# Layernorm with chunked attention and a low-rank feed-forward on eight cores: the prologue reordered, and the work at the end split differently

**Trace summary.** How to read it: one execution, slowest core, us unless ns; L and a number is a source line. 1 busy time by engine, 2 the same in 40 slices (tenths; PEclk the granted TensorE clock), 3 DMA queues, 4 the chain that set the end, 5 groups by cost and what they waited for, 6 DMA issues and landing times.

```text
span 1696.2 us, 32998 instructions; the slowest of 8 cores (1692.7 to 1696.2 us)
## 1 busy us (share of the span) xinstructions
PE 1634.7 (96%) x9936; PEld 769.5 (45%) x9936; DVE 895.6 (53%) x1701; ACT 959.8 (57%) x3009; POOL 478.1 (28%) x346
## 2 busy tenths in 40 slices
PE   4989999999999999999999999999999999999986
PEld 1434444444444444444444444444444444444433
DVE  3145535363554636455463654646466474664565
ACT  2524565656556565655656566665655656556663
POOL 2003223222222312323232322323232332333333
PEclk9989999999999999999999999999999999999998
DMA  9972524436263443624335352443525334251424
GB/s 179 186 180 54 137 78 109 122 75 166 46 138 95 98 128 79 166 41 125 107 94 137 73 141 66 107 124 72 168 39 129 102 89 143 65 136 29 109 66 109
DMA packets 290392, 182.59 MB, mean 108 GB/s; under 512 B 263600, under 2 KB 263600, under 8 KB 288688
## 3 DMA queue, kind: packets, MB, share of 16 engines
q1 hardware_dynamic: 287056, 162.66, 38.7%
q0 software_dynamic: 3168, 17.83, 5.7%
HBM read 95.51 MB, written 33.55 MB: 76 GB/s over the span
## 4 chain that ended last, share of the span: by engine, by line
PE 78%; ACT 9%; DVE 7%; issue 4%; DMA 1%; DVEq 0%; ACTq 0%; POOL 0%; POOLq 0%
PE B L434 20%; PE B L561 13%; PE B L573 12%; PE B L531 12%; PE B L446 9%; ACT Ex L939 6%; PE B L535 3%; PE B L422 2%; DVE negm L775 2%; PE B L514 2%; PE B L476 2%; PE B L507 1%; ACT L939 1%; PE B L493 1%; DVE z L800 1%
## 5 line engine op out<-in xcount | busy, mean ns | idle before, releaser
L939 ACT ACTIVATE Ex<-B,negm 128x128 bf16<-128x128 f32 x992 | 354.5, 382 | 391.4 <-DVE negm L775 391.3
L379 POOL TENSOR_TENSOR Ex<-Ex,rz 128x1024 bf16<-128x1024 bf16 x124 | 235.1, 1896 | 879.9 <-DVE rz L798 875.0
L919 ACT ACTIVATE H_rot<-B,small 128x512 bf16<-128x512 f32 x480 | 326.9, 689 | 162.9 <-PE B L561 162.3
L561 PE MATMUL B<-P_fm,V 128*128 128x512 bf16 x1024 | 297.4, 379 | 1.1 <-DVE P_fm L738 1.1
L573 PE MATMUL B<-H_rot,U 128*128 128x512 bf16 x960 | 278.2, 379 | 0.9 <-ACT H_rot L919 0.9
L531 PE MATMUL B<-wo,attn 128*128 128x512 bf16 x1024 | 246.8, 385 | 14.8 <-DVE attn L807 10.1
L446 PE MATMUL B<-wv,xn_fm 128*128 128x512 bf16 x1024 | 240.8, 379 | 0.0
L434 PE MATMUL B<-xn_fm,wq 128*128 128x512 bf16 x1024 | 235.8, 382 | 3.6 <-ACT q_fm L926 2.2
L434 PE MATMUL B<-xn_fm,wk 128*128 128x512 bf16 x1024 | 230.9, 379 | 0.0
L392 POOL TENSOR_TENSOR out_st<-out_st,bob 128x1024 f32<-128x1024 f32 x64 | 149.4, 2350 | 284.5 <-DMA out_st<-L_attn_hidden_states 280.6
L939 ACT ACTIVATION_READ_ACCUMULATOR Ex<-B,negm 128x1 f32 x992 | 219.3, 221 | 0.0
(11 more groups left out here) (79 smaller groups left out, 1568.3 us busy)
## 6 DMA issues: line engine op xcount, KB each, us to landing
out_st<-L_attn_hidden_states SPq DMA_DIRECT2D x64, 512.0 KB, 4.3
out<-out_st SPq DMA_DIRECT2D x64, 512.0 KB, 3.2
x_ring<-L_attn_hidden_states SPq DMA_DIRECT2D x56, 512.0 KB, 8.5
x_ring<-L_attn_hidden_states POOLq DMA_DIRECT2D x8, 512.0 KB, 17.3
V<-L_ffn_V POOLq DMA_DIRECT2D x2, 1024.0 KB, 24.4
U<-L_ffn_U POOLq DMA_DIRECT2D x2, 1024.0 KB, 30.3
wq<-L_attn_wq POOLq DMA_DIRECT2D x2, 1024.0 KB, 32.3
wk<-L_attn_wk POOLq DMA_DIRECT2D x2, 1024.0 KB, 44.1
```

The costliest lines, as they stand in the source:

```text
L379: gp.tensor_tensor(e, e, rz1[:, 8 * (n % 2):8 * (n % 2) + 8].unsqueeze(2) .to_broadcast([128, 8, 128]), ALU.mult).then_inc(p_norm, 1)
L561: mm = pe.matmul(out[:], V1[:, (g * 2 + rc) * 128:(g * 2 + rc + 1) * 128], P_fm[:, rc * 512:(rc + 1) * 512], start=(rc == 0), stop=(rc == 1))
L919: ac.activation(h_of(i, g), B[b][:], AF.Gelu_apprx_tanh, bias=b1_f[:, g:g + 1]).then_inc(read[b], 1)
L939: ex = ac.activation(ex_of(n)[:, (4 * r + p) * 128:(4 * r + p + 1) * 128], B[S_EVEN + r][:, p * 128:(p + 1) * 128], AF.Exp, bias=negm[:, o ...
```

**Old kernel.**

| | before |
|---|---|
| time, median of 3 runs (lowest, highest) | 1726.04 us (1696.96, 1981.01) |
| profiled execution: time, span of the slowest core | 1697.98 us, 1696.2 us |
| granted TensorE clock, mean of each core | 0.990 to 0.992 |
| TensorE / weight load / VectorE / ScalarE / GpSimd busy | 96% / 45% / 53% / 57% / 28% |

**Computes.**

```python
xn = layernorm(x)                                  # no affine part, eps 1e-5
q, k, v = (xn @ w.T + b for each of the three)     # 16 heads of 64, chunks of 128 rows
intra = softmax(q k^T / 8) v                       # inside a chunk
inter = softmax(q k_mean^T / 8, chunks j <= c) v_mean   # means of k and v of each chunk
attn = (intra + inter) @ wo.T + bo
ffn = (gelu((xn @ U1) @ V1 + b1) @ U2) @ V2 + b2   # rank 256, width 4096
out = x + attn + ffn
```

**Modification.** In the prologue ScalarE computes the inverse deviation of each tile by itself, a first `Ln` on the constant eps comes before any data, the turned tiles go alternately through banks TB and AVB, and ScalarE copies them out, into `q_fm[1]`, which serves as the first super-chunk's normalised input. The first tile of x is loaded on SyncE's queue. Tiles 4 to 7 are normalised and turned amid the last four key projections; the value means and scores of step 0 move behind the next super-chunk's first projection. The loads of tiles 8 to 11 and of the first residual tiles are put between the first transposing DMAs. In the last super-chunk ScalarE takes the `av` copies, and VectorE's `inverses` is split so that the maxima of a step come before the second half (`inverse2`) of the step before. The diff, cut:

```diff
     for st in range(4):
-        fill(("xnt", st), TB)
+        fill(("xnt", st), AVB if st % 2 else TB)
...
+    xn_first = q_fm[1]
...
+    def xn_of(i):
+        return xn_fm if i else xn_first
...
# SyncE
+            sp.dma_start(out=x_tile(0), in_=x_h[0:128, :]).then_inc(d_x[0], 16)
             sp.dma_start(out=ident_b[:], in_=identb_c.ap()).then_inc(d_cst, 16)
...
-            for u in range(3):
-                load_res(u)
...
-                for t in range(4 * i + 8, 4 * i + 12):
-                    load_x(t)
+                    for t in range(4 * i + 8, 4 * i + 12):
+                        load_x(t)
                 for s in range(8):
                     turn(8 * i + s)
+                    if i == 0 and s < 2:
+                        load_x(8 + 2 * s)
+                        load_x(9 + 2 * s)
+                        load_res(s)
+                    elif i == 0 and s == 2:
+                        load_res(2)
# GpSimd
-            for t in range(4):
+            for t in range(1, 4):
                 gp.dma_start(out=x_tile(t),
# TensorE
                     if more and s == 0:
...
                         qk(i + 1, 0)
-                    if n:
-                        scores(n)
-                        scores2(n)
+                    if n == 0:
+                        value_means(0)
+                    scores(n)
+                    scores2(n)
...
             for j in range(16):
                 qk(0, j)
+                if j >= 12 and nsc > 1:
+                    xn_turn(j - 8)
             for s in range(8):
                 value(0, s)
-            value_means(0)
-            scores(0)
-            scores2(0)
-            if nsc > 1:
-                for t in range(4, 8):
-                    xn_turn(t)
# VectorE
             def inverses(n):
-                c = n // 2
+                inverse(n)
+                inverse2(n)
+
+            def inverse(n):
                 sl = slice(8 * (n % 2), 8 * (n % 2) + 8)
                 for r in range(2):
                     ve.wait_ge(*read_of(("s", n, r)))
...
                 ve.reciprocal(rz1[:, sl], z1[:, sl]).then_inc(v_rz, 1)
+
+            def inverse2(n):
+                c = n // 2
                 ve.wait_ge(s_exp2, n + 1)
...
+            ln_stats(0)
-            for t in range(4):
+            for t in range(1, 4):
                 ln_stats(t)
+                ln_apply(t - 1)
+            ln_apply(3)
...
-            normed(0)
...
                 for t in range(4, 8):
                     ln_stats(t)
+                normed(4)
             k_means(0)
...
-            maxima(0)
-            shift2(0)
-            if nsc > 1:
-                normed(4)
...
                     n = 8 * i + s
+                    maxima(n)
+                    if not more:
+                        if s:
+                            inverse2(n - 1)
+                        if s in (2, 4):
+                            q_out(i, s // 2 - 1)
+                        if s >= 5:
+                            o_out(i, (s - 5) // 2, (s - 5) % 2)
+                        shift2(n)
+                        inverse(n)
+                        continue
...
# ScalarE
+            def av_out(n):
+                cc, hf = n % 8 // 2, n % 2
+                ac.wait_ge(*full_of(("av", n)))
+                ac.activation(attn[cc % 2][:, hf * 512:hf * 512 + 512], B[AVB][:],
+                              AF.Copy).then_inc(read[AVB], 1)
...
+            def xnt_out(t):
+                ac.wait_ge(*full_of(("xnt", t)))
+                cols, b = turned(t)
+                ac.activation(cols, bf(b).rearrange("p (a b) -> p a b", a=8),
+                              AF.Copy).then_inc(read[b], 1)
...
+            def inverse_std_of(t):
+                ac.wait_ge(v_stat, t + 1)
+                ac.activation(rstd[:, t:t + 1], mv[:, 2 * t + 1:2 * t + 2], AF.Ln,
+                              bias=eps[:]).then_inc(s_own, 1)
+                ac.wait_ge(s_own, t + 1)
+                ac.activation(rstd[:, t:t + 1], rstd[:, t:t + 1], AF.Exp,
+                              scale=-0.5).then_inc(s_rstd, 1)
...
-            inverse_std(0)
+            ac.wait_ge(v_eps, 1)
+            ac.activation(warm[:], eps[:], AF.Ln)
+            inverse_std_of(0)
+            inverse_std_of(1)
+            xnt_out(0)
+            inverse_std_of(2)
+            xnt_out(1)
+            inverse_std_of(3)
+            xnt_out(2)
+            xnt_out(3)
+            ac.activation(warm[:], eps[:], AF.Gelu_apprx_tanh)
...
             for j in range(16):
                 qk_out(0, j)
-            if nsc > 1:
-                inverse_std(1)
+                if j == 9 and nsc > 1:
+                    inverse_std(1)
...
+                    if not more and s >= 2:
+                        av_out(n - 2)
+            av_out(8 * nsc - 2)
+            av_out(8 * nsc - 1)
```

More of the change, by code:

```diff
@@ L72, in attention @@
                 fill(("qk", i + 1, 0))
-            if n:
-                score_fills(n)
+            if n == 0:
+                fill(("vm", 0), AVB)
+            score_fills(n)
             if more and s:
@@ L104, in bank_table @@
         fill(("qk", 0, j))
+        if j >= 12 and nsc > 1:
+            fill(("xnt", j - 8), AVB if j % 2 else TB)
     for s in range(8):
         fill(("v", 0, s))
-    fill(("vm", 0), AVB)
-    score_fills(0)
-    if nsc > 1:
-        for st in range(4):
-            fill(("xnt", 4 + st), TB)
     for i in range(nsc):
@@ L183, in build_nc @@
     eps = sb("eps", [128, 1], F32)
+    warm = sb("warm", [128, 1], F32)
     ksum = sb("ksum", [128, 32], F32)
@@ L207, in build_nc @@
     v_bv, v_bob = sem("v_bv"), sem("v_bob")
+    v_eps = sem("v_eps")
     v_stat, v_xn, v_km, v_max, v_rz, v_rz2, v_own = (
@@ L240, in st_tile, with turned @@
         return out_st[:, (u % RR) * 1024:(u % RR + 1) * 1024]
+    def xn_of(i):
+        return xn_fm if i else xn_first
+    def turned(t):
+        cols = xn_of(t // 4)[:].rearrange("p (ec f) -> p ec f", ec=8)
+        b = bank[("xnt", t)][0]
+        return cols[:, :, t % 4 * 128:t % 4 * 128 + 128], b
     last = 8 * (nsc - 1)
@@ L412, in xn_turn @@
                 for ec in range(8):
-                    mm = pe.transpose(bf(TB)[:, ec * 128:(ec + 1) * 128],
+                    mm = pe.transpose(bf(turned(t)[1])[:, ec * 128:(ec + 1) * 128],
                                       xn_tm[:, (t % 2) * 1024 + ec * 128:
                                             (t % 2) * 1024 + ec * 128 + 128], ident_b[:])
-                mm.then_inc(full[TB], 1)
+                mm.then_inc(full_of(key)[0], 1)
             def low_rank(i, rc):
@@ L422, in low_rank @@
                     mm = pe.matmul(out[:], U1[:, (rc * 8 + dc) * 128:(rc * 8 + dc + 1) * 128],
-                                   xn_fm[:, dc * 512:(dc + 1) * 512],
+                                   xn_of(i)[:, dc * 512:(dc + 1) * 512],
                                    start=(dc == 0), stop=(dc == 7))
@@ L434, in qk @@
                     mm = pe.matmul(out[:], w[:, (fc * 8 + ec) * 128:(fc * 8 + ec + 1) * 128],
-                                   xn_fm[:, ec * 512:(ec + 1) * 512],
+                                   xn_of(i)[:, ec * 512:(ec + 1) * 512],
                                    start=(ec == 0), stop=(ec == 7))
@@ L445, in value @@
                 for ec in range(8):
-                    mm = pe.matmul(out[:], xn_fm[:, ec * 512 + st * 128:ec * 512 + st * 128 + 128],
+                    mm = pe.matmul(out[:],
+                                   xn_of(i)[:, ec * 512 + st * 128:ec * 512 + st * 128 + 128],
                                    wv[:, (half * 8 + ec) * 512:(half * 8 + ec + 1) * 512],
@@ L623, in attention @@
                         if i == 0:
-                            pe.wait_ge(*read_of(("xnt", 7)))
+                            for t in range(6, 8):
+                                pe.wait_ge(*read_of(("xnt", t)))
                         else:
@@ L653, in _ @@
             pe.wait_ge(d_u1, 16)
-            pe.wait_ge(*read_of(("xnt", 3)))
+            for t in range(2, 4):
+                pe.wait_ge(*read_of(("xnt", t)))
             for rc in range(2):
@@ L694, in ln_stats @@
                 st6 = bns[:, 12 * (t % 2):12 * (t % 2) + 12]
-                if t < 8:
+                if t == 0 or t >= 8:
+                    ve.wait_ge(d_x[t % XR], 16 * max(1, t // XR - (t % XR > 0)))
+                elif t == 4:
+                    ve.wait_ge(d_xp[0], 16)
+                else:
                     ve.wait_ge(d_xp[t % XR], 16 * (t // XR + 1))
-                else:
-                    ve.wait_ge(d_x[t % XR], 16 * (t // XR - 1))
                 if st == 0 and t:
@@ L706, in ln_apply @@
                 st, sl = t % 4, t % 2
-                ve.wait_ge(s_rstd, t // 4 + 1)
+                ve.wait_ge(s_rstd, t // 4 + 4 if t >= 4 else t + 1)
                 if t >= 10:
@@ L714, in ln_apply, with normed @@
```

(49 more changed lines are left out.)

**Estimate beforehand.** The prediction took TensorE as the limit over most of the span (96% busy), with gains only at three places where it waits: 1697 - 6 - 10 - 8 = about 1673 us, range 1657 to 1692.

**Effect.** The kernel now needs 1.0% less time.

| | before | after |
|---|---|---|
| time, median of 4 runs (lowest, highest) | 1712.02 us (1696.96, 1981.01) | 1680.68 us (1679.45, 1734.18) |
| ratio to before, 95% interval | | 0.9899 [0.9870, 0.9927] |
| profiled execution: time, span of the slowest core | 1697.98 us, 1696.2 us | 1679.81 us, 1678.3 us |
| granted TensorE clock, mean of each core | 0.990 to 0.992 | 0.994 to 0.997 |

A forecast was written before the change was run, and what follows sets the result against it.

The forecast's parts named there:

- Prologue: Before the first full-width product: its start moves from 27.1 us to near 20.5 us, a gain of about 6 us.
- The caution that the gain can't be much more: Prologue: weights must keep up, with DMA engines over 90% busy in the first two slices, so about 6 us.
- Second super-chunk: Between value means at 103.8 us and the next projection's products: 16.4 us lost, of which about 10 us is gained.
- four transposes: Second super-chunk: they stay, now amid key projections, at 1.0 us each.
- The means and first scores: Second super-chunk: about 2 us of means and scores stay.
- 16.4: Second super-chunk: 13.8 us until the next projection starts plus 2.6 us for its slower 16 products.
- End: Last super-chunk: maxima first saves 1.2 us in each of seven steps, 8 us with the output products' waits.
- ScalarE's wait for the maxima: End: 2.4 to 3.0 us before a step's exponentials, because VectorE first sums the previous second softmax.
- The feared ways to end slower: Weights hold TensorE at the start, loads delay transposing DMAs, ScalarE's copies stall exponentials: about 1703 us; slower by over 2%, 0.03.

**Why the prediction was right in its direction and too large in its gain.**

The forecast was 1673 us, 24 us less than before, as 6 us in the prologue, 10 us at the second super-chunk and 8 us at the end. The kernel took 1679.81 us, about 17 us less (ratio 0.9899 [0.9870, 0.9927]).

**Main cause of the measured outcome.** The two parts at the start put TensorE 20.3 us ahead: the second step's scores start at 107.01 us in place of 127.27 us, and nothing of that is lost over the next 1,500 us. The larger share is the turning of tiles 4 to 7 amid key projections, with the moved loads, 13.8 us; the prologue alone is worth 5.5 us. The part at the end, which was to bring 8 us, brings none: with the last super-chunk put back alone the kernel took 1678.62 us, 1.2 us less than the changed kernel. That the total is off by no more than 7 us is in part luck, because the second super-chunk brought 3.8 us more than forecast.

**Prologue: right in size.** The first full-width product was forecast near 20.5 us and starts at 20.39 us. With the prologue's part alone the kernel took 1692.37 us, 5.5 us less than before, for a forecast of 6 us. The caution that the gain can't be much more, because the DMA engines are busy, held too: that kernel waits 1.5 us for wv. The path was not quite the one forecast, in which only the last tile's apply, transpose and copy follow its statistics: the first transpose waited until 12.98 us for a small constant, and the last tile's inverse deviation, at 16.41 us, stood behind ScalarE's copies of two earlier tiles.

**Second super-chunk: right mechanism, too small.** Forecast 10 us, measured 13.8 us. The forecast kept four transposes (the turning of one tile each) at 1.0 us each. That is what a tile took in the kernel before, where TensorE stood idle between them and was granted 0.52 of its clock (109 to 117.6 us). Amid key projections, at a granted clock of 1.00, a tile costs 0.45 us. Four of them cost 1.8 us, not 4. The means and first scores took 1.4 us (100.30 to 101.73 us), not 2. With these, 16.4 - 1.8 - 1.4 = 13.2 us. The Trainium skill, "TensorE: Matmul & The Clock Gate", section "Wait — 56ns, not 53.3ns?", gives 55.6 ns from one 128-column product to the next at 2.4 GHz and 106.7 ns at 1.2 GHz. For the eight of a tile that is an estimate of 0.45 us at the upper level, and this case's trace agrees with 0.45 us.

**End: the step that failed.** The forecast read ScalarE's wait for the maxima (2.4 to 3.0 us a step) as the limit, took 1.2 us off each of seven steps (first exponential of step 0 to that of step 7), and put what the new order delays at nothing. The wait did fall below 1 us, and steps 0, 1, 3 and 5 take 4.4 to 4.6 us, where steps took 5.2 to 6.5 us before. But VectorE's list held more ahead of the maxima than the sum that the forecast named: at the end of steps 1 and 3 stood the two copies of Q_fm, 0.67 us each, and TensorE waits for these. They now stand in steps 2 and 4, behind the maxima and the second inverse. The first of them frees the PSUM bank for the other half of the second feed-forward product, and the first output product waits for the second. So TensorE stood idle for 2.77 and 2.98 us and then ran at a granted clock of 0.67 and 0.63. Steps 2 and 4 took 9.65 and 8.18 us, and the seven steps 41.66 us for 42.96 us before. With the two copies alone moved to the end of steps 1 and 3, the seven steps took 33.90 us and the kernel 1670.98 us, 8.8 us less. So the gain was there, 9.1 us of steps for the forecast 8 (and 7.6 us of time against the kernel with the old order at the end), and the copies' place took 7.8 us of the steps.

**What took the rest of the end.** From step 7's first exponential to the end of the last add it is 20.6 us before and 24.2 us after. The last transposing DMA stands in SyncE's queue behind the load of the last residual tile. Before, its data came 1.5 us after that load was issued; now it comes 1.0 us ahead of it. With the Q_fm copies moved alone that stretch still took 23.9 us; with the load put behind the transpose as well it took 18.7 us and the kernel 1667.66 us, 3.3 us less than with the copies moved alone (the stretches differ by more than the times, because the traced core of the second kernel enters the last super-chunk 1.6 us later). The chain that this lengthens was not in the forecast.

**The feared ways to end slower did not happen.** ScalarE's in-order attention copies cost nothing that was seen: with them back on VectorE the kernel took 1680.90 us, no different from the changed kernel. That was measured with the Q_fm copies late, and not with them early. The kernel before had TensorE's largest wait of the end at these copies, where the forecast looked at ScalarE (total us, times, longest):

```profile
PE B L531 <- DVE attn L807: 10.1, 4, 4.9
```

After, it is 4.6 us in three waits. The weights held TensorE back for 0.4 and 0.2 us. The loads between the first transposing DMAs were not put back by themselves; the trace shows no wait of TensorE for those transposes.

What stays open is how the loss at the two late copies splits between the idle time and the lower clock after it, since moving the copies removes both. From the trace, idle time is 5.75 us, and the slower products are 1.7 us for the 16 (5.30 less 3.62) and 1.2 us for the 8 (3.07 less the 1.89 that 8 take at full pace).

**What to carry to other kernels.**

When an engine's list is reordered so that one consumer gets its input sooner, go through every operation that moves back and ask who waits for it. Here two copies of 0.67 us, moved behind the next step's first operations, cost all that the new order brought. Take the price of moved work from a stretch like the one that it moves into: a turned tile cost TensorE 0.45 us where it was kept busy, and 1.01 us where it was not. When a stage gets faster, look again at the in-order DMA queue behind it, because a transfer that used to be issued in time can now stand behind one that nothing waits for yet.

**What the runs showed of the hardware.**

After the two waits at the end TensorE was granted a lower clock: 0.67 in the 5.1 us after an idle 2.77 us, and 0.63 in the 4.6 us after an idle 2.98 us. It was 1.00 in the 2.2 us up to the end of the first wait. A shorter wait went either way: TensorE stands idle for 1.83 us ahead of step 1's scores both in the changed kernel, where the 16 products behind them then take 3.62 us, and in the kernel with the Q_fm copies moved, where the granted clock is then 0.72 (1612 to 1618 us). At the start, the granted clock of the record is no guide: it reads 1.00 from 9 to 23 us, while a turned tile takes 1.01 us there (18.12 us), just what it took in the kernel before where the record shows 0.52.

The last transposing DMA took 6.0 us from issue to landing in the changed kernel, issued 0.5 us behind a 512 KB load, 5.6 us with the Q_fm copies moved alone, and 4.5 us where the load was put behind it; most others took 3.7 us. The Trainium skill, "DMA: Bandwidth & Descriptors", section "Issuing engines are not separate DMA queues", says that DMAs which different engines start run on the same 16 DMA engines and interleave. Here SyncE started both transfers, and the 6.0 us agree with shared engines; no run tells that from the order of the queue.
